# Softmax weights in PSUM for VectorE's message products, in the edge stages of a graph network kernel

## The diff under test

The softmax weights of a chunk are copied by VectorE to one of two places in PSUM bank 7, and VectorE's message products read them there instead of in SBUF. ScalarE's messages and TensorE's sum of weights read SBUF as before. The rescaling factor moves from bank 7 to bank 6, where the expanded destination scores also lie; ScalarE's copy of these (`expand`) gets a wait for the rescaling of the current chunk.

```diff
-        psX, psR, psA, psF = ps[0:R, 4, 0:P], ps[:, 5, 0:R], ps[:, 6, 0:R], ps[:, 7, 0:3]
+        psX, psR, psA, psF = ps[0:R, 4, 0:P], ps[:, 5, 0:R], ps[:, 6, 0:R], ps[:, 6, 2 * P:2 * P + 3]
         psCol, psCol2 = ps[0:R, 4, 256:257], ps[0:R, 4, 258:259]
+        psW = [ps[:, 7, q * P:q * P + R] for q in range(2)]
...
                 def expand():
                     act.wait_ge(S("expanded"), n * 4 + 4)
+                    if c:
+                        act.wait_ge(S("rescaled"), c)
                     act.wait_ge(S("ce"), n * CE - (CE - 1))
...
                         nc.vector.tensor_tensor(hj(wd[:, u, :]), hj(wt[:, u, :]), dist, ALU.mult).then_inc(S("weights"), 1)
+                        dve.wait_ge(S("weights"), n)
                     else:
                         dve.sem_inc(S("weights"), 1)
+                    nc.vector.tensor_copy(psW[c % 2], (wd if layer == 0 else wt)[:, u, :]).then_inc(S("weights_ps"), 1)
...
             def message_of(dve, c, u, j):
                 nc.vector.tensor_tensor(msg[:, j % NSLOT, :].rearrange("p (h d) -> p h d", h=H), g[:, u, j, 0:D].rearrange("p (h d) -> p h d", h=H),
-                                        weight(u, j).to_broadcast([P, H, DH]), ALU.mult).then_inc(S("msg_dve"), 1)
+                                        hj(psW[c % 2])[:, :, j:j + 1].to_broadcast([P, H, DH]), ALU.mult).then_inc(S("msg_dve"), 1)
...
                     if j == BY_DVE[0]:
-                        dve.wait_ge(S("weights"), c + 1)
+                        dve.wait_ge(S("weights_ps"), c + 1)
```

## The computation

```python
ft = (feat @ W).reshape(n, H, OUT)
e = e_src[src] + e_dst[dst]
e = jnp.where(e >= 0, e, NEG_SLOPE * e)
emax = jax.ops.segment_max(e, dst, num_segments=n)
ex = jnp.exp(e - emax[dst])
denom = jax.ops.segment_sum(ex, dst, num_segments=n)
a = ex / denom[dst] * dist        # second layer: without dist
m = ft[src] * a
out = jax.ops.segment_sum(m, dst, num_segments=n)
```

## Baseline

| What | us |
|---|---|
| median time | 3535.73 |
| the profiled execution's own time | 3544.5 |
| its span | 3542.4 |
| TensorE matmul busy | 3015.2 (85%) |
| VectorE busy | 2544.1 (72%) |
| ScalarE busy | 2297.3 (65%) |
| GpSimd busy | 2128.5 (60%) |
| first stage, 400 to 1100 us: ScalarE's wait for VectorE ahead of the exponential | 125.2 in 34 chunks |
| second stage, 2000 to 2900 us: ScalarE's wait for gathered rows | 68.1 in 37 waits |

### Its profile

The page is one execution under the profiler, slowest core; times in us unless marked ns, Lnnn a source line. Parts: engine busy times, 40 slices in busy tenths (PEclk is TensorE's granted clock), DMA queues, the critical chain, the costliest instruction groups (busy, mean ns, idle before and its releaser), DMA issues. The chain is left out here.

```text
span 3542.4 us, 82319 instructions
## 1 busy us (share of the span) xinstructions
PE 3015.2 (85%) x22671; PEld 2267.9 (64%) x22671; DVE 2544.1 (72%) x8331; ACT 2297.3 (65%) x8890; POOL 2128.5 (60%) x2224
## 2 busy tenths in 40 slices
PE   7399999999999874999966499999898989864998
PEld 5266666666666553899954266666666666534998
DVE  6288787888787775344455488888888888784777
ACT  3277676777676632444423389989898888863665
POOL 3577777777777256566631677777777777262000
PEclk9599998999899855999988699999999999956999
DMA  7655555555555266322258555555555555242222
GB/s 182 135 142 136 133 142 135 135 143 134 136 141 129 57 210 177 103 78 78 78 164 230 134 145 144 148 139 141 141 146 140 139 140 139 66 156 79 68 68 66
DMA packets 534216, 460.40 MB, mean 130 GB/s; under 512 B 315117, under 2 KB 457059, under 8 KB 533790
## 3 DMA queue, kind: packets, MB, share of 16 engines
q0 software_dynamic: 90400, 250.88, 25.6%
q1 hardware_dynamic: 442429, 204.60, 23.1%
q10 hardware_dynamic: 960, 0.01, 0.0%
HBM read 378.47 MB, written 76.70 MB: 128 GB/s over the span
## 5 line engine op out<-in xcount | busy, mean ns | idle before, releaser
L902 POOL DMA_INDIRECT e1g<-rows,srcE x832 | 832.3, 1000 | 264.8 <-issue 251.6
L1169 DVE TENSOR_TENSOR acc<-acc,ps 128x384 f32 x1664 | 902.4, 542 | 117.1 <-PE ps L1194 78.5
L902 POOL DMA_INDIRECT e0g<-rows,srcE x832 | 810.2, 974 | 260.8 <-issue 249.9
L1181 ACT ACTIVATE e1msg<-e1g,e1wt 128x32 f32<-128x32 f32 x4160 | 904.0, 306 | 48.4 <-PE ps L1194 43.9
L1181 ACT ACTIVATE e0msg<-e0g,e0wd 128x64 f32<-128x64 f32 x2704 | 688.6, 334 | 79.4 <-PE ps L1194 64.5
L1193 PE MATMUL ps<-e1onehot,e1msg 128*128 128x128 f32 x3328 | 591.8, 302 | 70.9 <-DVE e1msg L1143 35.5
L1193 PE MATMUL ps<-e0onehot,e0msg 128*128 128x128 f32 x3328 | 632.0, 316 | 7.8 <-issue 2.1
L1193 PEld LDWEIGHTS ps<-e1onehot,e1msg 128*128 128x128 f32 x3328 | 452.0, 197 | 177.8 <-DVE acc L1169 102.6
L1193 PEld LDWEIGHTS ps<-e0onehot,e0msg 128*128 128x128 f32 x3328 | 470.9, 205 | 120.0 <-issue 67.2
L1194 PE MATMUL ps<-e0onehot,e0wt 128*4 128x128 f32 x1664 | 337.0, 286 | 0.0
L1194 PE MATMUL ps<-e1onehot,e1wt 128*8 128x128 f32 x1664 | 333.3, 283 | 0.0
(11 more groups left out here) (346 smaller groups left out, 4756.9 us busy)
## 6 DMA issues: line engine op xcount, KB each, us to landing
e0relrow<-rel_rows SPq DMA_DIRECT2D x52, 512.0 KB
e1relrow<-rel_rows SPq DMA_DIRECT2D x52, 512.0 KB
ex_xs<-xs SPq DMA_DIRECT2D x56, 257.0 KB, 2.8
e0g<-rows,srcE POOLq DMA_INDIRECT x832
e0edw<-edst SPq DMA_DIRECT2D x832, 3.0 KB
e1g<-rows,srcE POOLq DMA_INDIRECT x832
e1edw<-edst SPq DMA_DIRECT2D x832, 6.0 KB
t_ya<-yab SPq DMA_DIRECT2D x24, 512.0 KB, 6.9
```

Source lines behind the costliest of these rows:

```text
L902: nc.gpsimd.indirect_dma_start(g[:, u, j, :], None, k.rows, bass.IndirectOffsetOnAxis(ap=row, axis=0),).then_inc(S(f"gathered{u}"), 16)
L1169: nc.vector.tensor_tensor(window, window, aggr[j % NSLOT], ALU.add).then_inc(S("added"), 1)
L1181: last = nc.scalar.activation(msg[:, j % NSLOT, h * DH:(h + 1) * DH], g[:, u, j, h * DH:(h + 1) * DH], ACT.Copy, scale=weight(u, j)[:, h, :])
```

## Measured

Run time went up by 4.4%.

The changed kernel takes 3694.68 us (3687.51 to 3700.3), against 3535.22 us for the kernel before: a ratio of 1.0444, 95% interval 1.043 to 1.0459, so 159 us slower. The profiled execution's span is 3692.2 us.

What follows compares the result with a forecast made beforehand. GpSimd's gathers were taken to pace both edge stages, with ScalarE taking over the second after the change. 3536 + 42 (second stage) - 10 (first) = 3568 us; predicted 3566 us, range 3535 to 3602.

Steps and rivals of the forecast that it cites:

- the new wait moves the pace of the second stage from GpSimd to ScalarE: Second stage: ScalarE, held by its wait for the rescaling, sets the pace at 21.75 us a chunk against GpSimd's 20.9.
- a chunk was put at ScalarE's busy time plus the pause: Second stage: ScalarE absorbs its waits of 0.44 and 1.96 us, so a chunk takes 21.05 - 2.40 + 3.1 = 21.75 us.
- the pause was put at 3.1 us: Second stage: ScalarE's expand copy, at 2715.62 before, must wait for the rescaling's end at 2718.64, about 3.1 us.
- 42 us were forecast: Second stage: ScalarE's slower pace loses 0.8 us in each of 52 chunks, about 42 us; GpSimd's gain there is worth nothing.
- the first stage would hide the pause and keep 10 us from shorter gathers: First stage: over 3.6 us of other ScalarE idle time a chunk mostly hides the stall; GpSimd's 10 us are kept.
- messages from PSUM no longer hold the gathers: Both stages: gathers starting during VectorE's two-SBUF-operand multiplications are held; removing this may save 20 and 10 us over 52 chunks.
- The forecast of 30 us for both stages: Gathers no longer held by VectorE's messages: 20 us in the second stage and 10 us in the first.
- its alternative of 3506 us: ScalarE's stall shrinks into idle time in both stages, shorter gathers set the pace: 3536 - 30 us; faster given 0.13.

Runs made afterwards that it cites:

- e0g: Not a run: a buffer in the profile rows of the first stage, written by the DMA of gathered rows (e0g<-rows,srcE), for which ScalarE waits; it has no measured kernel time.

## Looking back

### Why the prediction had the direction and missed the size

**The main cause.** An edge stage goes through 52 chunks of 16 tiles of 128 edges. Once a chunk, ScalarE, which runs its list in order, had to hold back its copy of the expanded scores until VectorE had rescaled the accumulator for the chunk then being added, and all its later messages stood behind that wait. In the second stage this was 3.71 us of 23.90 us in a chunk. Putting the wait alone into the kernel before, with the messages left in SBUF, gave 3692.04 us, as slow as the whole change (3694.68 us). Keeping the change but moving the rescaling factor to a bank that needs no wait gave 3517.77 us. About half of the loss, 81 of 159 us, came through the lower clock that TensorE fell to behind the pause.

**Right: the new wait moves the pace of the second stage from GpSimd to ScalarE.** GpSimd, whose gathers set the pace before, idled 401.4 us there instead of 264.8, and ScalarE's wait for gathered rows, 1.96 us in a chunk before, vanished.

**Wrong, and the largest miss: a chunk was put at ScalarE's busy time plus the pause, 18.65 + 3.1 = 21.75 us, as if ScalarE's waits for TensorE would be absorbed.** The chunk took 23.90 us. ScalarE's pause left TensorE idle for 2.66 us, and the clock then granted was 0.55 in the stretch of 6.7 us behind it, where it had been 0.96: for some 6 us TensorE worked at its lower level of 1.2 GHz, and four instructions of a tile took 1.2 instead of 0.7 us. The kernel lets ScalarE run only four tiles ahead of TensorE, so ScalarE waited again, 0.20 and 1.32 us, where it had waited 0.44 us before. With seven products whose result nothing reads put into that pause of TensorE, the granted clock was 1.00 over most of the stage against 0.86, those waits were gone, and the kernel took 3613.2 us: 81 of the 159 us are the clock. The Trainium skill, "TensorE: Matmul & The Clock Gate", Part 1 on the clock gate, says that a gate lets through half or all of the pulses by how busy the engine has been, 1.2 or 2.4 GHz; the trace agrees, with 0.50 behind the pause and 1.00 where it was filled.

**Wrong in size: the pause was put at 3.1 us.** That stood for the distance in the old trace from the copy's start, 2715.62, to the rescaling's end, 2718.64, which is 3.02 us. It became 3.71 us, and stayed so with TensorE's clock kept up. ScalarE's messages of a chunk's last tile (with the next one's first, hence x16) and TensorE's products of the last tile, before the change (first two lines) and after it:

```profile
2712.24 3.48 ACT L1181 ACTIVATE e1msg<-e1g,e1wt 128x32 f32<-128x32 f32 x16
2714.17 0.68 PE L1193 MATMUL ps<-e1onehot,e1msg 128*128 128x128 f32 x4 [1.08 <-DVE e1onehot L1140]
...
2719.15 3.48 ACT L1186 ACTIVATE e1msg<-e1g,e1wt 128x32 f32<-128x32 f32 x16
...
2721.76 0.71 PE L1198 MATMUL ps<-e1onehot,e1msg 128*128 128x128 f32 x4
```

Before, the products began 1.93 us after the messages, and TensorE had even waited ahead of them. After, they began 2.61 us after the messages, as TensorE still had two older tiles and score products to do. The rescaling comes behind that tile and ended 4.47 and 4.50 us after its products had begun. That TensorE was less far along because ScalarE no longer waits 1.96 us for gathered rows ahead of these messages is a reading of these two chunks, not tested. So the second stage loses 65 us by the pause itself (1192.8 us with TensorE kept busy, against 1127.6), where 42 us were forecast.

**Wrong: the first stage would hide the pause and keep 10 us from shorter gathers.** It became 16 us longer. Its spare time was read from ScalarE's wait of 3.6 us a chunk for VectorE's difference ahead of the exponential. The waits of the kernel before between 200 and 1100 us (us in total, times, longest):

```profile
ACT e0wt L959 <- DVE e0dd L1091: 161.9, 44, 4.0
...
ACT e0msg L1181 <- PE ps L1194: 53.5, 98, 1.9
...
ACT e0esrc L945 <- DMA e0g<-rows,srcE: 39.0, 27, 4.8
```

And of the changed kernel:

```profile
ACT e0ad L958 <- issue: 148.1, 43, 4.0
ACT e0wt L962 <- DVE e0dd L1094: 128.6, 43, 3.9
...
PE ps L1198 <- ACT e0msg L1186: 55.4, 35, 1.9
...
ACT e0msg L1186 <- PE ps L1199: 9.5, 16, 0.8
```

The pause is 148.1 / 43 = 3.4 us a chunk; the wait ahead of the exponential shrank only from 161.9 / 44 = 3.7 to 128.6 / 43 = 3.0 us. Most of it was no slack: by the kernel's order that difference is worked out behind the same late copy and the late messages (argued, not tested). ScalarE's waits for TensorE, 53.5 to 9.5 us, and for gathered rows, 39.0 us to none, absorbed more. With the latter gone GpSimd no longer set the pace there either, so its shorter gathers (963 instead of 974 ns) bought nothing. With the same wait, but ScalarE's copy behind its messages of tile 4 instead of tile 1, the first stage took 1093.5 us: 7 us less than before the change, and 23 less than after it.

**Right, and lost: messages from PSUM no longer hold the gathers.** The gather read for the forecast started inside a message product and took 1.16 us with both operands in SBUF; the one in the same place took 0.95 us with one operand in PSUM. In the second stage of the kernel before, 49 gathers started in the first 0.25 us of a message product; all were held, and took 1.14 us on average. With the weights in PSUM and ScalarE's copy moved to tile 4, 59 started there, none was held, and they took 0.95 us. Without the pause this is worth what GpSimd gains: mean gathers of 975 and 965 ns instead of 1000 and 974 ns, 832 x (25 + 9) ns = 28 us, in that kernel, which took 0.992 of the time; with the factor in another bank they were 978 and 972 ns, 20 us. The forecast of 30 us for both stages was right in size, and its alternative of 3506 us is close to what the kernel with the later copy took (3510.51 us). The Trainium skill, "Advanced Engine Details and Errata", GPSIMD Details, says that GpSimd shares a read and a write interface with VectorE, in conflict with instructions of two SBUF inputs; the trace agrees with these lengths.

**How the loss adds up.** By the stage lengths of the profiled executions: 81 us by TensorE's clock, 65 by the pause in the second stage, 16 in the first, 162 in all. The medians differ by 159 us. The spans of these two executions differ by 150 us, so the sum is no closer than some 10 us.

**Left open.** Whether the two reads of bank 6 without the wait would disturb each other was not tried. The Trainium skill, "PSUM — Partial Sum Buffer", on bank collisions, says that two engines may not use one bank at once in the same quadrant of partitions, reads included; no run here shows it. The later copy was not tried with messages from SBUF, so what moving it is worth by itself is not known.

### What to carry to other kernels

Before a buffer is moved into a bank or slot that another engine uses, look in the old trace at when the event to wait for happens against when the waiting instruction runs: here 3.0 us later, on an engine that was busy for 18.65 us of a chunk's 21.05. Put the wait where it is already met (3510.51 us), or the buffer where none is needed (3517.77 us). And count what an idle gap does downstream: of the first stage's wait behind the new one only 33 of 162 us gave way to a pause of 148 us, and a pause that reaches TensorE is paid again at its lower clock.

### What the hardware did that was not expected

A pause of 2.66 us on TensorE in a chunk of 23.9 us was followed by a granted clock of 0.55 instead of 0.96 in the next stretch of 6.7 us, chunk after chunk (0.86 between 2100 and 3000 us); products without use in that pause made the kernel 81 us faster. In the first stage the clock fell now and then too, to 0.50 from 882 to 888 us behind an idle stretch of 2.2 us, but it was 0.95 between 200 and 1100 us after the change and 0.92 before, so the first stage's 16 us are not the clock's.

VectorE's message product takes about the same time from PSUM (median 414 ns in the changed kernel, 407 ns in the second stage with the factor in bank 5) as from SBUF (417 ns): what PSUM operands gave, they gave to GpSimd.
